# Re-ordering the attention turns of a gated cross-attention kernel on three engines

## The chip, the cores and the metric

The kernel runs on one core of one Trainium2 chip. The metric is the time of one execution on the device, in microseconds (us); the median of three runs of the kernel before is 424.6 us. The work is shared by five engines that run their own instruction streams and meet only at semaphores: TensorE (PE in the profile, its weight loads PEld), VectorE (DVE), ScalarE (ACT), GpSimd (POOL), and SyncE (SP), which issues the DMAs.

## The reference

Eight tiles of 128 tokens by 256 features pass through a gated cross-attention and then a gated expert layer. Cut to what matters here:

```python
# x: (8, 128, 256), ctx: (8, 128, 128); 16 heads of 16
q = ln_heads(layernorm(x) @ Wq + bq)             # layer norm over each head's 16 numbers
k, v = ln_heads(y_main @ Wk + bk), y_main @ Wv + bv
k_dca, v_dca = ln_heads(...), ...                 # the last 16 rows of ctx, own weights
ctx = softmax(q k^T / 4) v + softmax(q k_dca^T / 4) v_dca
x = x + tanh(g0) * (ctx @ Wo + bo)
x = x + tanh(g1) * expert_layer(layernorm(x))     # top-8 of 2048 experts for each of 8 heads
```

The main keys (112) and the last 16 have a softmax of their own, so each head's 128 scores have two maxima and two sums.

## The kernel before, in words

The attention is done for one tile after another; tile t passes through several turns. The function `steps` runs a body `attention(t)` for t = -2 to 8, once on each engine: turns -2 to 1 and 6 to 8 are written out, turns 2 to 5 are a hardware loop. In turn t an engine does parts of up to five tiles: queries, keys and values of t+2, scores of t+1, the softmax of t, sums, projection and residual of t-1, the turning of the normalised x of t-2. Within an engine the order is that in which the code is written; nothing else re-orders it. After the last turn comes the expert stage (`experts`), which the change leaves as it is; it begins on VectorE with `top_keys(0)`, for which TensorE needs `context(7)`, the first expert layers and the similarities.

The parts of the turn that the change and the prediction name, with the lines of the profile:

- TensorE: `queries_keys` (L951 to L953), `turn_prob(t, g)` (eight 128x128 transposes of half g of the probabilities, L945 with output wide), `spread_sums` (L1015), `scores` (L982), `project` (L1024), `values` (L960 to L962), `turn_xn1` (L945, input xn), `turn_qk` (L945, output bank, input area), `context` (L1002, L1005).
- VectorE: `softmax_shift(t, g)` (two maxima L720 and two subtractions L724 for half g), `invert_sums` (L732), `take_context` (L738), `bias_qk` (L690, L692), `residual` (L744), `var_qk` (L698 to L708: a sum and a chain of small steps that find 1/sqrt), `norm_qk` (L712), `stats_x1` (three parts, L751, L756, L758), which before are laid between steps of `var_qk`.
- ScalarE: `exps(t, g)` (L460), `take_qk` (L452 to L454), `take_sums` (L473), `take_prob(t, g)` (copy of the transposed half out of PSUM, L466), `squares` (L441), `take_v` (L434), `take_xn1` (L483), `norm_x1` (L478).
- GpSimd: `copy_v`, `add_bo`, `rstd_x1`. SyncE: `load_tile(t)` (L286 to L288), three DMAs into one x and y buffer, issued once `values(t-1)` is done.

The waits on which the order acts: `scores(t+1)` overwrites the PSUM banks `wide` that hold the transposed probabilities, so it waits for both `take_prob(t, g)`. `context(t)` overwrites `bank[0]`, which holds the projection, so it waits for `residual(t-1)`, and it waits for `take_v(t+2)`. `spread_sums(t-1)` waits for `invert_sums(t-1)`, `take_context(t-1)` for `take_sums(t-1)`, `project(t-1)` for `take_context(t-1)`, and `residual(t-1)` for `project(t-1)`. `turn_qk(t+2)` writes `bank[3]`, which `take_xn1(t-2)` must have emptied.

## Time and profile before

| what | value |
|---|---|
| median of three runs | 424.6 us (422.77 to 425.93) |
| the profiled execution, its own time | 423.27 us |
| its span | 421.6 us |
| granted TensorE clock, mean over the span | 0.96 of full |
| busy: PE, PEld, DVE, ACT, POOL | 347.2, 301.6, 333.3, 219.2, 29.2 us |
| first `softmax_shift` (DVE L720) to the first `top_keys` (DVE L788) | 34.69 to 159.28 us after the start |
| one turn in the hardware loop (turns 4 and 5) | 14.28 us |

Times of single instructions are microseconds from the start of the span. The attention turns fill some 125 us of it, the expert stage the 262 us behind them. A row of the timeline gives start, duration, engine, line, operation, output and inputs, the number of instructions merged and, in brackets, how long the engine was idle before it and whom it waited for. A duration is longer than the distance to the next row's start where an engine overlaps the end of one instruction with the start of the next.

### The profile page before, as it was taken

The page shows a single profiled execution, that of the slowest core. Times are in us where ns is not written, and L with a number is a line of the kernel's source. Part 1 is how long each engine was busy: PE and PEld are TensorE (multiplying, and loading weights), DVE is VectorE, ACT ScalarE, POOL GpSimd, SP SyncE. Part 2 cuts the span into 40 slices and gives each one's busy share as a digit, 9 for nine tenths or more (in the row PEclk, how much of TensorE's full clock was granted, in tenths as well). Part 3 has the DMA queues.
Part 4 walks back from the last instruction along what each step waited for, and adds up shares of the span by engine and source line. Part 5 has one row for each costly group of instructions (what it writes and reads, how often), then busy time and mean ns, then how long its engine had stood idle before and what let it go on. Part 6 is the DMA issues. An engine that isn't in the chain of part 4 may idle for free.

```text
span 421.6 us, 13163 instructions
## 1 busy us (share of the span) xinstructions
PE 347.2 (82%) x5180; PEld 301.6 (72%) x5180; DVE 333.3 (79%) x1160; ACT 219.2 (52%) x468; POOL 29.2 (7%) x62
## 2 busy tenths in 40 slices
PE   0874887987866866847999999999998998993996
PEld 0663666775755755647898898898997997983985
DVE  3748877887786218799979899989989899899570
ACT  1144547646563435635855755746746647643510
POOL 4110111120122013000000000000000000000000
PEclk9969999899999989859999999999999999997999
DMA  7125343000000000225004104105005005005000
GB/s 240 59 68 172 116 131 110 1 19 19 0 2 0 3 0 1 109 96 203 2 3 148 70 2 166 48 0 206 7 0 213 0 0 213 0 2 214 5 14 14
DMA packets 15029, 28.18 MB, mean 67 GB/s; under 512 B 4882, under 2 KB 13332, under 8 KB 13844
## 3 DMA queue, kind: packets, MB, share of 16 engines
q1 hardware_dynamic: 14996, 27.73, 18.9%
q8 instruction: 22, 0.36, 0.4%
q14 instruction: 11, 0.09, 0.1%
HBM read 26.54 MB, written 1.18 MB: 66 GB/s over the span
## 4 chain that ended last, share of the span: by engine, by line
DVE 41%; PE 35%; issue 13%; ACT 8%; DMA 1%; DVEq 1%; SPq 0%; ACTq 0%
PE wide L1181 9%; PE wide L1162 6%; DVE wt_hi L899 6%; PE bank L1024 4%; DVE pick L808 3%; DVE area L864 2%; DVE z_k L875 2%; DVE area L874 2%; PE bank L1162 2%; DVE side_i L834 2%; DVE smax L720 2%; PE bank L1105 2%; PE bank L1190 2%; DVE top_i L792 1%; DVE area L738 1%
## 5 line engine op out<-in xcount | busy, mean ns | idle before, releaser
L1190 PE MATMUL bank<-up_sb,area 128*128 128x256 f32 x256 | 57.2, 382 | 0.7 <-ACT area L581 0.7
L1190 PEld LDWEIGHTS bank<-up_sb,area 128*128 128x128 f32 x256 | 48.0, 190 | 7.0 <-ACT area L581 0.8
L1181 PEld LDWEIGHTS wide<-wt_hi,area 128*128 128x128 bf16 x1536 | 40.4, 96 | 13.0 <-DVE wt_hi L899 8.2
L1181 PE MATMUL wide<-wt_hi,area 128*128 128x32 bf16 x1536 | 41.2, 177 | 8.4 <-DVE wt_hi L899 8.4
L542 ACT ACTIVATE area<-wide 128x512 bf16<-128x512 f32 x72 | 41.0, 599 | 7.7 <-PE wide L1128 5.1
L864 DVE TENSOR_TENSOR area<-lo_hi_k,iota_row 128x2048 bf16<-128x2048 bf16 x32 | 38.8, 1220 | 1.3 <-issue 1.3
L1162 PE MATMUL wide<-area 128*128 128x32 bf16 x1152 | 31.7, 178 | 5.3 <-DVE area L849 5.3
L1162 PEld LDWEIGHTS wide<-area 128*128 128x128 bf16 x1152 | 30.4, 97 | 5.7 <-DVE area L849 5.6
L899 DVE TENSOR_TENSOR wt_hi<-pick_hi,wt_part 64x1024 bf16<-64x1024 bf16 (+1 forms) x54 | 33.8, 626 | 0.7
L460 ACT ACTIVATE area<-area 128x1024 f32<-128x1024 f32 x16 | 17.0, 1065 | 28.0 <-DVE area L724 28.0
L581 ACT ACTIVATE area<-wide 128x512 f32<-128x512 f32 x32 | 19.1, 598 | 20.6 <-PE wide L1181 19.8
L573 ACT ACTIVATE area<-wide 64x256 f32<-64x256 f32 x48 | 18.2, 379 | 15.3 <-PE wide L1162 15.0
L1024 PE MATMUL bank<-wo_sb,area 128*128 128x256 f32 x64 | 16.6, 404 | 10.2 <-DVE area L738 10.2
L1128 PEld LDWEIGHTS wide<-hp_t,down_sb 128*128 128x128 f32 x192 | 23.4, 192 | 1.1
L1128 PE MATMUL wide<-hp_t,down_sb 128*128 (+1 forms) x192 | 24.0, 275 | 0.0
L466 ACT ACTIVATE area<-wide 128x1024 f32<-128x1024 f32 x16 | 16.5, 1031 | 13.4 <-PE wide L945 13.4
L1105 PE MATMUL bank<-h_t,wdown_sb 128*128 128x128 f32 x128 | 18.0, 299 | 5.6 <-DVE y_out L907 3.3
L792 DVE FIND_INDEX8 top_i<-top_v,bank 128x8 uint32<-128x45 f32 x120 | 21.7, 203 | 0.0
L720 DVE TENSOR_REDUCE smax<-wide 128x8 f32<-128x896 f32 (+1 forms) x32 | 20.1, 669 | 2.0 <-PE wide L982 2.0
L1105 PEld LDWEIGHTS bank<-h_t,wdown_sb 128*128 128x128 f32 x128 | 16.8, 212 | 6.6 <-issue 4.1
L1024 PEld LDWEIGHTS bank<-wo_sb,area 128*128 128x128 f32 x64 | 11.8, 194 | 13.4 <-issue 6.5
L724 DVE TENSOR_TENSOR area<-wide,smax 128x896 f32<-128x896 f32 (+1 forms) x32 | 20.6, 685 | 0.9
(167 smaller groups left out, 717.2 us busy)
## 6 DMA issues: line engine op xcount, KB each, us to landing
area<-lo_scratch SPq DMA_DIRECT2D x8, 2048.0 KB, 7.3
up_sb<-up SPq DMA_DIRECT2D x1, 2048.0 KB, 9.3
x<-x SPq DMA_DIRECT2D x1, 1024.0 KB, 5.7
area<-x_t SPq DMA_DIRECT2D x8, 128.0 KB, 2.0
wup_sb<-w_up_t SPq DMA_DIRECT2D x1, 1024.0 KB, 5.0
down_sb<-down_t SPq DMA_DIRECT2D x1, 1024.0 KB, 4.9
out<-y_out SPq DMA_DIRECT2D x8, 128.0 KB, 7.1
area<-w_kv SPq DMA_DIRECT2D x1, 512.0 KB, 4.0
```

Of the source, the lines that this page charges most:

```text
L542: act.activation(z_part[:, part, q, :, :].rearrange("p t c -> p (t c)"), bank[z_bank[q]], ACT.Copy).then_inc(s(("z_top_ready", "z_mid_read ...
L720: last = dve.tensor_reduce(smax[:, side, hs], sc[:, :, c0:c1], X, ALU.max)
L724: last = dve.tensor_tensor(shifted[:, hs, c0:c1], sc[:, :, c0:c1], smax[:, side, hs].unsqueeze(2).broadcast_to([P, HG, c1 - c0]), ALU.subt ...
L792: last = dve.max_index(top_i[:, i, :], top_v[:, i, :], sim)
L864: last = dve.tensor_tensor(pick_k[:, pairs, :].rearrange("p j (r i) -> p j r i", i=2), lo_hi_k[:, 0, pairs, :].unsqueeze(2).broadcast_to([ ...
L899: last = dve.tensor_tensor(wt_hi[rows, part, pairs, side * EC:(side + 1) * EC].rearrange("p j (r i) -> p j r i", i=2), pick_hi[rows, pairs ...
L1024: last = mm(bank[0][:, 0:D], ctx_t[:, r, :], wo_sb[:, r, :], start=r == 0, stop=r == RG - 1)
L1105: last = mm(bank[down_bank(t)][:, 0:P], wdown_sb[:, c, :], h_t[:, c, :], start=c == 0, stop=c == NC - 1)
L1128: last = mm(bank[z_bank[q]].rearrange("p (t c) -> p c t", c=4)[:, c, :], down_sb[:, 4 * q + c, :], hp_t[:, bass.ds(t * P, P)], start=c == ...
L1162: last = mm(bank[gather_bank[q]][:, j * 2 * EC:(j + 1) * 2 * EC].rearrange("p (s q c) -> p s q c", q=4, c=4), pick_r[:, pair, :], z_part[: ...
L1181: last = mm(bank[scatter_bank[q]][:, j * 2 * EC:(j + 1) * 2 * EC], pick_k[:, pair, :], wt_hi[:, part, pair, :], start=part == 0, stop=part ...
L1190: last = mm(bank[2][:, 0:D], wt_e[:, c, :], up_sb[:, c, :], start=c == 0, stop=c == EC - 1)
```

## The change

Only the order inside `attention(t)` changes, on three engines, and the place of two helpers: `take_context` is handed to `var_qk` as the one piece of work done meanwhile, and the three parts of `stats_x1` are no longer laid between its steps but run one after the other at the end of the turn.

```diff
 # ScalarE
             def attention(t):
-                if there(t):
-                    exps(t, 0)
                 if there(t + 1):
                     take_qk(t + 1)
+                if there(t):
+                    exps(t, 0)
+                if there(t):
+                    exps(t, 1)
+                if there(t + 2):
+                    squares(t + 2)
+                if there(t):
+                    take_prob(t, 0)
                 if there(t - 1):
                     take_sums(t - 1)
                 if there(t):
-                    take_prob(t, 0)
-                    exps(t, 1)
-                if there(t + 2):
-                    squares(t + 2)
+                    take_prob(t, 1)
+                if there(t + 2):
+                    take_v(t + 2)
                 if there(t - 2):
                     take_xn1(t - 2)
-                if there(t):
-                    take_prob(t, 1)
-                if there(t + 2):
-                    take_v(t + 2)
 # VectorE, var_qk
-                link(dve.tensor_scalar(qk_var[:, :], qk_ss[:, :], 1.0 / HD, EPS_QK, ALU.mult, ALU.add), lambda: meanwhile(0))
+                link(dve.tensor_scalar(qk_var[:, :], qk_ss[:, :], 1.0 / HD, EPS_QK, ALU.mult, ALU.add))
...
-                link(dve.tensor_scalar(root[:, :].bitcast(i32), qk_bits[:, :], -1.0, float(0x5F3759DF), ALU.mult, ALU.add), lambda: meanwhile(1))
+                link(dve.tensor_scalar(root[:, :].bitcast(i32), qk_bits[:, :], -1.0, float(0x5F3759DF), ALU.mult, ALU.add), meanwhile)
...
-                    if i == 0:
-                        meanwhile(2)
 # VectorE
             def attention(t):
                 if there(t):
                     softmax_shift(t, 0)
+                if there(t):
+                    softmax_shift(t, 1)
+                if there(t + 2):
+                    bias_qk(t + 2)
                 if there(t - 1):
                     invert_sums(t - 1)
-                if there(t):
-                    softmax_shift(t, 1)
-                if there(t - 1):
+                if there(t + 2):
+                    var_qk(t + 2, lambda: take_context(t - 1) if there(t - 1) else None)
+                    norm_qk(t + 2)
+                elif there(t - 1):
                     take_context(t - 1)
-                if there(t + 2):
-                    bias_qk(t + 2)
                 if there(t - 1):
                     residual(t - 1)
-                if there(t + 2):
-                    var_qk(t + 2, lambda part: stats_x1(t - 1, part) if there(t - 1) else None)
-                    norm_qk(t + 2)
-                elif there(t - 1):
                     for part in range(3):
 # TensorE
                 if there(t + 2):
                     queries_keys(t + 2)
+                if there(t):
+                    turn_prob(t, 0)
                 if there(t - 1):
                     spread_sums(t - 1)
                 if there(t):
-                    turn_prob(t, 0)
+                    turn_prob(t, 1)
+                if at(t, -2):
+                    fold_keys()
+                if there(t + 1):
+                    scores(t + 1)
                 if there(t - 1):
                     project(t - 1)
+                if there(t + 2):
+                    values(t + 2)
                 if there(t - 2):
                     turn_xn1(t - 2)
                 if there(t + 2):
-                    values(t + 2)
-                if there(t):
-                    turn_prob(t, 1)
-                if there(t + 1):
-                    scores(t + 1)
+                    turn_qk(t + 2)
                 if there(t):
                     context(t)
-                if at(t, -2):
-                    fold_keys()
-                if there(t + 2):
-                    turn_qk(t + 2)
```

TensorE in the hardware loop, kernel before, from `spread_sums` to `scores`:

```order
L1015 MATMUL bank<-area,spread 128x128 [waits rsum_ready]
L1015 MATMUL bank<-area,spread 128x128 x3
L987 ISA
L945 MATMUL wide<-ident,area 128x128 [waits prob_ready]
L945 MATMUL wide<-ident,area 128x128 x7
L219 REGISTER_ALU [waits ctx_t_ready]
L1024 MATMUL bank<-wo_sb,area 128x256 [waits x1_done]
...
L987 REGISTER_ALU
L945 MATMUL wide<-ident,area 128x128 [waits prob_ready]
L945 MATMUL wide<-ident,area 128x128 x7
...
L982 MATMUL wide<-area 128x256 [waits prob_t_ready]
```

The same stretch of TensorE in the changed kernel (its lines are two lower; L1013 is `spread_sums`, L943 a transpose, L980 `scores`, L1022 `project`, L958 `values`):

```order
L943 MATMUL wide<-ident,area 128x128 [waits prob_ready]
L943 MATMUL wide<-ident,area 128x128 x7
L1013 MATMUL bank<-area,spread 128x128 [waits rsum_ready]
L1013 MATMUL bank<-area,spread 128x128 x3
...
L943 MATMUL wide<-ident,area 128x128 [waits prob_ready]
...
L980 MATMUL wide<-area 128x256 [waits prob_t_ready]
L980 MATMUL wide<-area 128x256 x7
L219 REGISTER_ALU [waits ctx_t_ready]
L1022 MATMUL bank<-wo_sb,area 128x256 [waits x1_done]
L1022 MATMUL bank<-wo_sb,area 128x256 x3
L219 REGISTER_ALU
L958 MATMUL bank<-area 128x256 [waits ctx_t_ready,v_ready]
```

`spread_sums` moved behind the first half of the transposes and in front of the second, and `project` and `values` moved behind `scores`.

VectorE in the hardware loop, kernel before, from the first subtraction (L724) to the residual:

```order
L724 TENSOR_TENSOR area<-wide,smax 128x8x112 [waits prob_ready]
L724 TENSOR_TENSOR area<-wide,smax 128x8x16
...
L732 RECIPROCAL area<-bank 128x128 [waits spread_ps]
L720 TENSOR_REDUCE smax<-wide 128x8 [waits scores_ready]
...
L724 TENSOR_TENSOR area<-wide,smax 128x8x112 [waits prob_ready,dve_step]
L724 TENSOR_TENSOR area<-wide,smax 128x8x16
L738 TENSOR_TENSOR area<-bank,sums_all 128x512 [waits attn_ps,sums_ready]
...
L744 SCALAR_TENSOR_TENSOR x<-bank,gate,x 128x256
L698 TENSOR_REDUCE qk_ss<-area 128x32 [waits qk_sq_ready,x1_done]
```

The same engine in the changed kernel (its lines differ by one: L731 is the reciprocal, L743 the residual):

```order
L723 TENSOR_TENSOR area<-wide,smax 128x8x112 [waits prob_ready,dve_step]
L723 TENSOR_TENSOR area<-wide,smax 128x8x16
...
L731 RECIPROCAL area<-bank 128x128 [waits spread_ps]
L699 TENSOR_REDUCE qk_ss<-area 128x32 [waits qk_sq_ready]
...
L711 TENSOR_TENSOR area<-area,root 128x512 [waits qk_t_ps,dve_step]
...
L743 SCALAR_TENSOR_TENSOR x<-bank,gate,x 128x256
L750 BN_STATS stat<-x 128x6 [waits x1_done]
...
L755 BN_AGGR mv<-stat 128x2 [waits dve_step,rstd1_ready]
...
L757 TENSOR_SCALAR var<-mv 128x1 [waits dve_step]
```

The reciprocal moved behind both halves of the shift (and behind `bias_qk`, in the left-out rows), and the residual with its statistics moved from the middle of the turn to its end.

## Rows read from the trace of the kernel before

**Rows 1.** Timeline of VectorE, turn 4 (hardware loop), 90 to 105 us.
```profile
90.30 1.28 DVE L720 TENSOR_REDUCE smax<-wide 128x8 f32<-128x896 f32 x2
91.72 1.29 DVE L724 TENSOR_TENSOR area<-wide,smax 128x896 f32<-128x896 f32 x2
92.92 0.95 DVE L732 RECIPROCAL area<-bank 128x128 f32<-128x128 f32 x1
...
95.04 1.29 DVE L724 TENSOR_TENSOR area<-wide,smax 128x896 f32<-128x896 f32 x2
...
97.15 0.47 DVE L690 SCALAR_TENSOR_TENSOR area<-bank,xrstd,bqk 128x256 f32<-128x256 f32 x1
97.55 0.41 DVE L692 TENSOR_TENSOR area<-bank,bqk 128x256 f32<-128x256 f32 x1
99.59 0.48 DVE L744 SCALAR_TENSOR_TENSOR x<-bank,gate,x 128x256 f32 x1 [1.63 <-PE bank L1024]
...
104.58 1.28 DVE L720 TENSOR_REDUCE smax<-wide 128x8 f32<-128x896 f32 x2
```

**Rows 2.** Timeline of TensorE, end of turn 3 and turn 4.
```profile
86.10 0.69 PE L962 MATMUL bank<-bv_sb,side_rows 2*128 2x256 f32 x2
86.73 1.09 PE L945 MATMUL wide<-ident,area 128*128 128x128 f32 x8
88.93 1.15 PE L982 MATMUL wide<-area 32*128 32x256 f32 x16 [1.11 <-ACT area L466]
90.01 1.08 PE L1002 MATMUL bank<-area 128*32 128x128 f32 x32
...
94.11 1.05 PE L1015 MATMUL bank<-area,spread 128*128 128x128 f32 x8
95.00 1.04 PE L945 MATMUL wide<-ident,area 128*128 128x128 f32 x8
97.37 1.99 PE L1024 MATMUL bank<-wo_sb,area 128*128 128x256 f32 x8 [1.33 <-DVE area L738]
```

**Rows 3.** Timeline of VectorE, turns 0 and 1 (written out).
```profile
34.69 1.28 DVE L720 TENSOR_REDUCE smax<-wide 128x8 f32<-128x896 f32 x2
...
39.73 0.47 DVE L690 SCALAR_TENSOR_TENSOR area<-bank,xrstd,bqk 128x256 f32<-128x256 f32 x1
...
42.65 0.69 DVE L698 TENSOR_REDUCE qk_ss<-area 128x32 f32<-128x512 f32 x1 [2.11 <-ACT area L441]
...
46.66 1.28 DVE L720 TENSOR_REDUCE smax<-wide 128x8 f32<-128x896 f32 x2
...
60.55 1.28 DVE L720 TENSOR_REDUCE smax<-wide 128x8 f32<-128x896 f32 x2
```

**Rows 4.** Timeline of ScalarE, turn 0: the second exponential.
```profile
41.02 1.08 ACT L460 ACTIVATE area<-area 128x1024 f32<-128x1024 f32 x1
```

**Rows 5.** Timeline of VectorE, turns 6 and 7.
```profile
118.86 1.28 DVE L720 TENSOR_REDUCE smax<-wide 128x8 f32<-128x896 f32 x2
...
127.78 0.48 DVE L744 SCALAR_TENSOR_TENSOR x<-bank,gate,x 128x256 f32<-128x256 f32 x1 [2.17 <-PE bank L1024]
...
129.34 0.15 DVE L758 TENSOR_SCALAR var<-mv 128x1 f32<-128x1 f32 x1
131.17 1.29 DVE L720 TENSOR_REDUCE smax<-wide 128x8 f32<-128x896 f32 x2 [1.67 <-PE wide L982]
```

**Rows 6.** Timeline of TensorE, turn 7: the context.
```profile
142.05 1.08 PE L1002 MATMUL bank<-area 128*32 128x128 f32 x32 [1.21 <-ACT area L466]
```

**Rows 7.** Timeline of SyncE: the last of the three loads of a tile.
```profile
88.00 0.33 SPq L288 DMA_DIRECT2D area<-y_t  x1
```

**Rows 8.** DMA issues of the page: KB each, median us from issue to landing.
```profile
area<-y_t SPq DMA_DIRECT2D x8, 8.0 KB, 1.8
```

**Rows 9.** Timeline of TensorE, end of turn 2: the scores.
```profile
73.67 1.91 PE L982 MATMUL wide<-area 32*128 32x256 f32 x16 [1.11 <-ACT area L466]
```

**Rows 10.** Window of 75 to 77 us; the number behind POOL's is the granted clock.
```profile
75.00:77.00 2.00, 2.00 (x36) 1.39 (x32) 1.57 (x3) 0.00 (x0) 0.00 (x0) 0.50 0.00 0
```

More of the change, by code:

```diff
@@ L486, in attention @@
             def attention(t):
+                if there(t + 1):
+                    take_qk(t + 1)
                 if there(t):
                     exps(t, 0)
-                if there(t + 1):
-                    take_qk(t + 1)
-                if there(t - 1):
-                    take_sums(t - 1)
                 if there(t):
-                    take_prob(t, 0)
                     exps(t, 1)
@@ L497, in attention @@
                     squares(t + 2)
-                if there(t - 2):
-                    take_xn1(t - 2)
+                if there(t):
+                    take_prob(t, 0)
+                if there(t - 1):
+                    take_sums(t - 1)
                 if there(t):
@@ L503, in attention @@
                     take_v(t + 2)
+                if there(t - 2):
+                    take_xn1(t - 2)
                 if at(t, B - 1):
@@ L762, in attention @@
                     softmax_shift(t, 0)
-                if there(t - 1):
-                    invert_sums(t - 1)
                 if there(t):
                     softmax_shift(t, 1)
-                if there(t - 1):
-                    take_context(t - 1)
                 if there(t + 2):
@@ L771, in attention @@
                 if there(t - 1):
-                    residual(t - 1)
+                    invert_sums(t - 1)
                 if there(t + 2):
-                    var_qk(t + 2, lambda part: stats_x1(t - 1, part) if there(t - 1) else None)
+                    var_qk(t + 2, lambda: take_context(t - 1) if there(t - 1) else None)
                     norm_qk(t + 2)
                 elif there(t - 1):
+                    take_context(t - 1)
+                if there(t - 1):
+                    residual(t - 1)
                     for part in range(3):
@@ L1041, in attention @@
                 if there(t):
-                    turn_prob(t, 0)
+                    turn_prob(t, 1)
+                if at(t, -2):
+                    fold_keys()
+                if there(t + 1):
+                    scores(t + 1)
                 if there(t - 1):
                     project(t - 1)
+                if there(t + 2):
+                    values(t + 2)
                 if there(t - 2):
@@ L1047, in attention @@
                 if there(t + 2):
-                    values(t + 2)
-                if there(t):
-                    turn_prob(t, 1)
-                if there(t + 1):
-                    scores(t + 1)
+                    turn_qk(t + 2)
                 if there(t):
                     context(t)
-                if at(t, -2):
-                    fold_keys()
-                if there(t + 2):
-                    turn_qk(t + 2)
                 if at(t, B - 1):
```

## The prediction, on record before the changed kernel ran

> **What bounds the kernel now.** I read the timeline of VectorE first, because that engine is busy most of each attention turn. One turn in the hardware loop lasts 14.28 us, from the start of one first maximum to the next (90.30 to 104.58) [rows 1]. In it VectorE stands idle once for long, 1.63 us ahead of the residual at 99.59, and the releaser is the projection on TensorE [rows 1]. The rest is work in an unbroken row. So VectorE sets the turn, plus one wait. The reader is to see the loop that closes through it: both shifts, the context product, the projection (97.37, 1.99 us), the residual, the chain for 1/sqrt of tile t+2, the next shifts [rows 1, 2].
>
> Then the timeline of TensorE. It waits twice in the same turn: 1.33 us ahead of the projection for VectorE, and 1.11 us ahead of the scores for ScalarE's copy [rows 2]. The scores of the next tile end at 88.93 + 1.15 = 90.08, and VectorE starts on them at 90.30, as soon as it is free: before the change they come just in time. Only in the last turns, where there is no tile t+2 to prepare, does VectorE wait for them (1.67 us) [rows 5].
>
> The intention can be read from the orders: the projection's wait on VectorE shall be covered by the chain for tile t+2, and the scores shall come sooner. Both happen. But two things move onto the path, and they are what the sum is about.
>
> **The change, part by part.** No arithmetic is added or removed; every instruction keeps its shape. I lay out the new turn, from the moment at which VectorE starts the first maximum.
>
> Step 1, the two shifts. The first takes 2.62 us in the loop (90.30 to 92.92) [rows 1]; two together outside it take 5.04 (34.69 to 39.73) [rows 3], so the second is 2.52. Sum 5.14.
>
> Step 2, the bias of tile t+2 now stands in front of the reciprocal: 0.39 + 0.41 = 0.80 (97.15 to 97.55, and 0.41) [rows 1]. Then the reciprocal, 0.95 to its end [rows 1]. Before, the reciprocal came after one shift, at 2.6 us of the turn, and its result was early for TensorE. Now its result stands at 5.14 + 0.80 + 0.95 = 6.89.
>
> Step 3, TensorE. `spread_sums` waits for that reciprocal, and the second half of the transposes is queued behind it on the same engine, although its probabilities are ready at about 6.2 (shifts 5.14 and an exponential of 1.08 [rows 4]). So: hand-over 0.06, `spread_sums` 0.89 (94.11 to 95.00), second transposes to scores 2.20 (86.73 to 88.93, ScalarE's copy in between), scores 1.08 (88.93 to 90.01), and only then the projection, 1.99 [rows 2]. It ends at 6.89 + 0.06 + 0.89 + 2.20 + 1.08 + 1.99 = 13.11.
>
> Step 4, VectorE meanwhile. Its chain for tile t+2, context product included, is some 4 us of work behind the reciprocal, so it is through at about 11.5 and waits for the projection: a wait of about 1.5 us, as long as the one removed. The residual starts 0.23 after the projection's end (97.37 + 1.99 = 99.36 to 99.59) [rows 1, 2].
>
> Step 5, the residual and the three statistics. They now run bare at the end of the turn, each waiting for the one before. The written-out turn 6 shows this form: residual at 127.78, last part at 129.34 [rows 5], so with 0.10 to issue it 1.66 until the next maximum can start. Laid between other steps, they cost less before: the stretch from the reduction to the next maximum was 104.58 - 99.59 - 0.52 = 4.47 with the statistics [rows 1] against 46.66 - 42.65 = 4.01 without [rows 3], a price of 0.46 against now 1.66 - 0.52 = 1.14. The Trainium skill's page "VectorE: DVE Perf Modes", section "The DRAIN you can't avoid", says that in a row of chained VectorE operations the semaphore costs nothing extra, measured on eight copies. By that rule nothing would be lost by undoing the interleaving, and each turn would come out some 0.7 us shorter than by the rows; for three small operations that need each other's result the rows above decide, and I go by them.
>
> The turn is then 13.11 + 0.23 + 1.66 = 15.00 against 14.28: **+0.7 us for each of the four turns of the loop, +2.9**.
>
> What else could be late: TensorE has behind the projection `values`, `turn_xn1`, `turn_qk`, `context` and `queries_keys` before the next bias can run. With a wait of about 1 us for ScalarE's `take_xn1` in front of `turn_qk` (before, that copy had the whole second half of the turn) this second loop is about as long as the first; I allow 0 to 0.3 us a turn for it and take 0. The tile's loads sit between `values` and the next `queries_keys`: the last is issued 1.2 us after `values` ends (86.79 to 88.00) [rows 2, 7] and lands 1.8 later [rows 8], 3.0 in all, where the new order leaves about 3.5 in the loop and 2.4 in turns 0 and 1. I take 0.2 in turn 1.
>
> The turns written out, by the same steps:
> - Turn 0 gains. There are no sums and no projection yet, and `squares` follows a second exponential that starts as soon as its shift is done (about 39.85, as the next row of VectorE starts at 39.73 [rows 3]; it was 41.02 [rows 4]). VectorE's wait of 2.11 us for `squares` [rows 3] shrinks by 1.15.
> - Turn 1: 5.04 + 0.2 + 0.80 + 0.95 + 0.06 + 0.89 + 2.20 + 1.08 + 1.99 + 0.12 + 1.66 = 14.99 against 13.89 (46.66 to 60.55) [rows 3]: +1.1. The hand-over 0.12 is that of the written-out turns.
> - Turn 6 has no tile t+2: the same without bias and without 0.2, 13.99, against 12.31 (118.86 to 131.17) [rows 5]: +1.7. Here VectorE's chain is gone, so nothing is covered and the long way through TensorE is paid in full.
> - Turn 7: `context(7)` waits for the residual of tile 6, which waits for the projection, which waits for sums that ScalarE now copies behind the first transposed half. By the same steps it starts 11.3 us into the turn, against 142.05 - 131.17 = 10.88 [rows 5, 6]: +0.4.
>
> Behind `context(7)` the orders are the same, so the expert stage starts later by the sum and takes as long as before. Sum: -1.15 + 1.1 + 2.9 + 1.7 + 0.4 = **+4.95 us**. The profiled execution took 423.27, so it would be 428.2; the median of the runs shown is 424.6, 1.3 above it. Against that median the forecast is 429.5 us.
>
> **The rivals.**
>
> Rival A, faster: the chain through TensorE isn't the bound, and VectorE runs its own work without a wait. The place is the projection, and the point is whether it ends before VectorE has finished `norm_qk`, at about 11.5 us of the turn; by my steps it ends at 13.1, so 1.6 us would have to be missing from them. Then a turn is 14.28 - 1.63 + 0.7 = 13.35, 0.9 shorter, in turns 1 to 5; with turn 0's 1.15 and nothing lost in turns 6 and 7 this is -5.8, 418.8 us. For it speaks that the long wait is real; against it that each link of the chain has its own row and that they are in program order.
>
> Rival B, no change to be told: the losses are smaller than worked out, because `spread_sums` finds its reciprocal earlier (part of the shifts overlaps) or the statistics are cheaper bare. If the 0.7 of the statistics isn't lost, seven turns give 4.9 back and the sum is about 0: 424.7 us.
>
> Rival C, slower than forecast: TensorE's clock. In this trace the granted clock falls to half of full, 1.2 GHz, around 75 us [rows 10], and the scores then take 1.91 us instead of 1.15 [rows 9, 2]. The engine had waited 1.11 us in front of them. Under the new order TensorE waits in front of `spread_sums`, of the scores and of `turn_qk` in every turn of 15 us. If each of five turns held one such stretch and it cost 0.8 us on the path, it would be 4 more: 433.5 us. The Trainium skill's page "TensorE: Matmul & The Clock Gate", section "What's actually happening", says that the throttled state is the default and that activity releases it; by that rule more idle time in a turn can only bring more of these stretches. The trace shows turns with 2.4 us of such idle time at full clock, so I don't count on it.
>
> **How the numbers follow.** Forecast as worked out (426 to 433): 0.50. Rival B: 0.28. Rival C: 0.12. Rival A: 0.10. A measurement of this kernel can tell about 1% (4.2 us) from no change. The forecast lies just past that bound; of its 0.50 I put 0.40 beyond it and 0.10 within, with Rival C 0.52 beyond, and of Rival B a tenth or so either side. Chances: faster 0.11, within 1% 0.35, slower 0.54. The range takes in rival C, and B down to half of the way to A: 421 to 435 us.
>
> **What would show it.** Right: in the loop, turns of 15.0 us; TensorE idle about 1 us or more in front of `spread_sums`, released by the reciprocal; the projection directly behind the scores without a wait; VectorE idle 1 to 2 us in front of the residual still; residual to next maximum 1.66 us; turn 0 shorter by about 1.1 us; turn 6 about 14 us. Wrong: turns near 13.4 us with VectorE never idle (A), turns of 14.3 us with the statistics packed closer (B), or several windows in the attention stage at half clock (C). A wait of `queries_keys` for its tile would be a cost that I priced at 0.2 us in one turn only.

## The result, and the profile after

The changed kernel took 431.0 us (median of three runs, 429.11 to 434.7) against 424.6: the ratio is 1.018, 95% interval 1.013 to 1.023. It is slower: the whole interval lies above 1, though the difference is below 2%. The forecast of 429.5 lies 1.5 us below the measurement. The profiled execution took 431.0 us against 423.27, which is +7.7, where the steps gave +4.95. The expert stage took as long as before: from the first `top_keys` to the end of the span 262.4 us (429.3 - 166.90) against 262.3 (421.6 - 159.28). So the whole loss is made ahead of it, in the start of the kernel and in the attention turns. Their starts, read as the first maximum of each turn on VectorE, give this table.

| stretch | before | after | difference | predicted |
|---|---|---|---|---|
| start to turn 0 | 34.69 | 36.44 | +1.75 | 0 |
| turn 0 | 11.97 | 10.78 | -1.19 | -1.15 |
| turn 1 | 13.89 | 15.56 | +1.67 | +1.1 |
| turn 2 | 15.08 | 15.38 | +0.30 | +0.7 |
| turn 3 | 14.67 | 15.48 | +0.81 | +0.7 |
| turn 4 | 14.28 | 15.50 | +1.22 | +0.7 |
| turn 5 | 14.28 | 15.21 | +0.93 | +0.7 |
| turn 6 | 12.31 | 14.09 | +1.78 | +1.7 |
| turn 7 to first `top_keys` | 28.11 | 28.46 | +0.35 | +0.4 |
| sum: first `top_keys` | 159.28 | 166.90 | +7.62 | +4.95 |

Without the start the turns give +5.87 where +4.95 was predicted.

Turns 2 and 3 of before hold a stretch at half clock [rows 9, 10], those of after none, so the clean comparison of a loop turn is turns 4 and 5.

The timeline of VectorE, changed kernel, turn 4 and the first part of turn 5 (start, duration, line, operation, output and inputs, count, and in brackets the idle time before it and its releaser):

```profile
93.64 1.29 DVE L719 TENSOR_REDUCE smax<-wide 128x8 f32<-128x896 f32 x2 [0.33 <-issue]
...
98.93 0.48 DVE L691 SCALAR_TENSOR_TENSOR area<-bank,xrstd,bqk 128x256 f32<-128x256 f32 x1
...
99.66 0.95 DVE L731 RECIPROCAL area<-bank 128x128 f32<-128x128 f32 x1
...
107.11 0.48 DVE L743 SCALAR_TENSOR_TENSOR x<-bank,gate,x 128x256 f32 x1 [1.22 <-PE bank L1022]
107.75 0.43 DVE L750 BATCH_NORM_STATS2 stat<-x 128x6 f32 x1 [0.15 <-DVE x L743]
108.44 0.18 DVE L755 BATCH_NORM_AGGREGATE mv<-stat 128x2 f32<-128x6 f32 x1 [0.27 <-DVE stat L750]
108.66 0.15 DVE L757 TENSOR_SCALAR var<-mv 128x1 f32<-128x1 f32 x1
109.14 1.29 DVE L719 TENSOR_REDUCE smax<-wide 128x8 f32<-128x896 f32 x2 [0.32 <-issue]
...
114.44 0.48 DVE L691 SCALAR_TENSOR_TENSOR area<-bank,xrstd,bqk 128x256 f32<-128x256 f32 x1
...
115.17 0.95 DVE L731 RECIPROCAL area<-bank 128x128 f32<-128x128 f32 x1
```

The wait for the projection is still there: 1.22 us where it was 1.63 [rows 1]. It now stands at the end of the turn, and behind it come the residual and its statistics with nothing between them. The row at 109.14 has a gap that the rows of before don't have: 0.32 us of "issue" ahead of the first maximum, time in which the engine waits for nothing that the profile shows.

TensorE in the same turn:

```profile
100.66 1.16 PE L1013 MATMUL bank<-area,spread 128*128 128x128 f32 x8 [1.10 <-DVE area L731]
101.66 1.04 PE L943 MATMUL wide<-ident,area 128*128 128x128 f32 x8
103.81 1.15 PE L980 MATMUL wide<-area 32*128 32x256 f32 x16 [1.11 <-ACT area L466]
104.89 1.99 PE L1022 MATMUL bank<-wo_sb,area 128*128 128x256 f32 x8
...
108.30 0.44 PE L943 MATMUL bank<-ident,xn 128*128 128x128 f32 x2
109.76 0.63 PE L943 MATMUL bank<-ident,area 128*128 128x128 f32 x4 [1.03 <-ACT xn_t L483]
...
112.20 1.13 PE L949 MATMUL bank<-area 128*128 128x256 f32 x4
...
116.17 1.16 PE L1013 MATMUL bank<-area,spread 128*128 128x128 f32 x8 [1.10 <-DVE area L731]
```

Here the reader sees two ways round. `spread_sums` waits 1.10 us for the reciprocal, and behind it second transposes, scores and projection follow in a row, with only ScalarE's copy in between: that is the loop of the forecast, closed through the residual. The other goes on from the projection (104.89) to `values`, `turn_xn1`, 1.03 us of wait for ScalarE's `take_xn1`, `turn_qk`, `context`, `queries_keys` (112.20), the bias on VectorE (114.44) and the reciprocal (115.17), back to `spread_sums` (116.17). It is as long as the turn, 15.51 us. So is every way round in a loop that repeats itself; which of the two has slack can't be read from these rows, and e3, e5 and e6 were run to tell.

The start of the kernel on TensorE, changed kernel:

```profile
17.63 3.65 PE L1076 MATMUL wide<-keys_sb,area 64*128 64x45 f32 x32
...
23.21 1.22 PE L960 MATMUL bank<-bv_sb,side_rows 2*128 2x256 f32 x2
...
27.10 2.08 PE L949 MATMUL bank<-area 128*128 128x256 f32 x4 [1.63 <-DMA area<-y_t]
```

and SyncE's queue, the first and the last of the three loads of tile 1:

```profile
24.46 0.33 SPq L286 DMA_DIRECT2D area<-x_t  x1
...
25.30 0.43 SPq L288 DMA_DIRECT2D area<-y_t  x1
```

`fold_keys` (L1076) now stands ahead of `values(0)`. The loads wait for `values(0)`, and so do the queries and keys of tile 1 for the loads: 1.63 us.

TensorE in turn 7:

```profile
142.18 1.69 PE L943 MATMUL wide<-ident,area 128*128 128x128 f32 x8 [2.82 <-ACT area L460]
144.48 2.08 PE L1013 MATMUL bank<-area,spread 128*128 128x128 f32 x8 [0.60 <-DVE area L731]
...
151.32 1.08 PE L1000 MATMUL bank<-area 128*32 128x128 f32 x32 [0.47 <-issue]
```

and the windows of that stretch (stretch, its length, busy time of PE, PEld, DVE, ACT and POOL, then the granted clock, DMA share and GB/s):

```profile
140.00:142.00 2.00, 0.00 (x0) 0.00 (x0) 2.00 (x4) 1.19 (x2) 0.87 (x2) 1.00 0.00 0
...
144.00:146.00 2.00, 1.52 (x7) 1.52 (x8) 0.42 (x1) 1.56 (x2) 0.00 (x0) 0.50 0.00 0
146.00:148.00 2.00, 2.00 (x11) 1.89 (x11) 0.69 (x1) 0.60 (x1) 0.00 (x0) 0.50 0.00 0
```

TensorE idles for 2.82 us and is then granted 0.50 of its clock, 1.2 GHz. `context(7)` comes 12.88 us into the turn (151.32 - 138.44) where 11.3 was forecast and 10.88 measured before [rows 5, 6]. Before, TensorE ran at full clock up to the context, and the half clock fell into the stretch behind it, which took 17.23 us to the first `top_keys` against 15.58 now. The two almost cancel. The granted clock of before was 0.61 from 152 to 154 us and 0.54 from 154 to 156, and its projection of the last tile took 2.70 us there instead of 1.99.

### The profile page after: what moved, and what is told of

It reads as the page before. It is cut to its first block, busy times and chain, and to the rows that moved or that the text cites. A ratio compares the mean times of both kernels' runs of the same rounds, so it can differ in the third digit from the quotient of the medians.

```text
span 429.3 us, 13151 instructions
## 1 busy us (share of the span) xinstructions
PE 353.6 (82%) x5165; PEld 304.9 (71%) x5180; DVE 334.3 (78%) x1160; ACT 220.0 (51%) x468; POOL 29.0 (7%) x62
## 4 chain that ended last, share of the span: by engine, by line
PE 39%; DVE 38%; issue 13%; ACT 6%; DMA 1%; DVEq 1%; SPq 1%; ACTq 0%
PE wide L1179 9%; PE wide L1160 6%; DVE wt_hi L897 6%; PE bank L1022 4%; DVE smax L719 3%; DVE pick L806 3%; DVE area L862 2%; DVE z_k L873 2%; DVE area L872 2%; PE bank L1013 2%; PE bank L1160 2%; DVE side_i L832 2%; ACT area L466 2%; PE wide L980 2%; PE bank L1188 2%
## 5 line engine op out<-in xcount | busy, mean ns | idle before, releaser
L897 DVE TENSOR_TENSOR wt_hi<-pick_hi,wt_part 64x1024 bf16<-64x1024 bf16 (+1 forms) x54 | 33.8, 626 | 0.7
L582 ACT ACTIVATE area<-wide 128x512 f32<-128x512 f32 x32 | 19.1, 598 | 20.6 <-PE wide L1179 19.7
L574 ACT ACTIVATE area<-wide 64x256 f32<-64x256 f32 x48 | 18.2, 379 | 15.5 <-PE wide L1160 15.2
L434 ACT ACTIVATE area<-bank,side_mask 128x256 f32<-128x256 f32 (+1 forms) x16 | 6.7, 471 | 34.2 <-PE bank L960 34.2
L943 PE MATMUL wide<-ident,area 128*128 128x128 f32 x128 | 18.4, 290 | 5.2 <-ACT area L460 5.1
L723 DVE TENSOR_TENSOR area<-wide,smax 128x896 f32<-128x896 f32 (+1 forms) x32 | 20.6, 686 | 0.9
L943 PEld LDWEIGHTS wide<-ident,area 128*128 128x128 f32 x128 | 15.6, 150 | 7.0 <-ACT area L460 6.6
```

The lines of the kernel that those rows point to most:

```text
L723: last = dve.tensor_tensor(shifted[:, hs, c0:c1], sc[:, :, c0:c1], smax[:, side, hs].unsqueeze(2).broadcast_to([P, HG, c1 - c0]), ALU.subt ...
L897: last = dve.tensor_tensor(wt_hi[rows, part, pairs, side * EC:(side + 1) * EC].rearrange("p j (r i) -> p j r i", i=2), pick_hi[rows, pairs ...
L943: return pe.transpose(to, what, ident[:, :])
```

## The experiments

Each ratio is against the kernel before, run on the same chip in the same rounds, with its 95% interval. Each diff moves calls within `attention(t)`.

### e1: the keys of the expert stage folded behind the values

```diff
 # TensorE, changed kernel
-                if at(t, -2):
-                    fold_keys()
...
                 if there(t + 2):
                     values(t + 2)
+                if at(t, -2):
+                    fold_keys()
```

> The changed kernel with one part undone: in turn -2 TensorE does values(0) ahead of fold_keys, so that the loads of tile 1 start earlier. Theory 1 (the later loads of tile 1 cost the 1.75 us by which the first maximum starts later, 36.44 against 34.69): the first maximum back at about 34.7, every later turn as in the changed kernel (15.5 us in the loop), total about 1.7 us less, 429.3. Rival (the first turns have slack, or the shift came from run to run differences of the loads): the first maximum stays at about 36.4 and the time at 431.

Measured: 430.42 us, ratio 1.016 (1.010 to 1.021). Turn 0 starts at 34.01 instead of 36.44, turns of the loop unchanged (91.22 to 106.72 is 15.50). The start is won back in the profiled execution. But the median is within the spread of the changed kernel, and four of the other experiments, which leave `fold_keys` ahead of `values(0)`, start turn 0 at 33.8 to 34.9 us too. In them `fold_keys` takes 2.0 to 2.2 us; in the changed kernel and in e6 it takes 3.65, turn 0 starts at 36.4 and 36.6, and the queries and keys of tile 1 wait for their load. So the order alone doesn't cost the 1.75 us. It takes the order and slow matmuls in that stretch: the new order puts `fold_keys` on the path to the loads, and matmuls of half-clock length there make it long. e1 by itself can't tell the two apart, since its `fold_keys` was fast as well (1.99 us); the comparison over all traces does. That it falls there in some executions and not in others was seen; why was not tested.

### e2: the reciprocal between the two shifts again

```diff
 # VectorE, changed kernel
                     softmax_shift(t, 0)
+                if there(t - 1):
+                    invert_sums(t - 1)
...
-                if there(t - 1):
-                    invert_sums(t - 1)
 # TensorE
-                if there(t):
-                    turn_prob(t, 0)
                 if there(t - 1):
                     spread_sums(t - 1)
+                if there(t):
+                    turn_prob(t, 0)
```

> The changed kernel with the reciprocal back between the two shifts and spread_sums back in front of the first transposes; the projection stays behind the scores. Theory 1 (the late reciprocal holds the second transposes): the second exponential ends at 6.0 + 1.1, transposes at 7.1, scores 9.3, projection 10.4 to 12.4, residual 12.6 and 2.0 to the next maximum: a turn of 14.7 instead of 15.5, five turns, about -4: 427 us. Rival (only the projection's place counts): turns stay at 15.5 and the time at 431. Second rival (TensorE's own row of work, with its wait for take_xn1, is the second bound): not below 14.2 a turn.

Measured: 448.16 us, ratio 1.056 (1.049 to 1.064). A miss by 21 us, and in the other direction. The timeline of VectorE in one loop turn of e2:

```profile
104.29 0.96 DVE L731 RECIPROCAL area<-bank 128x128 f32<-128x128 f32 x1 [2.46 <-PE bank L1003]
...
117.72 0.48 DVE L743 SCALAR_TENSOR_TENSOR x<-bank,gate,x 128x256 f32 x1 [3.64 <-PE bank L1022]
119.74 1.29 DVE L719 TENSOR_REDUCE smax<-wide 128x8 f32<-128x896 f32 x2 [0.32 <-issue]
```

and that of TensorE:

```profile
102.20 1.96 PE L1003 MATMUL bank<-area,sum_ones 128*32 128x128 f32 x32
...
108.85 1.09 PE L943 MATMUL wide<-ident,area 128*128 128x128 f32 x8 [0.89 <-ACT area L460]
111.69 2.09 PE L980 MATMUL wide<-area 32*128 32x256 f32 x16 [1.74 <-ACT area L466]
113.70 3.78 PE L1022 MATMUL bank<-wo_sb,area 128*128 128x256 f32 x8
```

I had overlooked where the sums come from. The reciprocal reads what `context` (L1003) writes, and the changed kernel does `context` behind projection, values and `turn_xn1`. One shift into the turn it isn't there yet, and VectorE stops with the second half of its shift queued behind. In the one loop turn of e2 that ran at full clock this stop is short:

```profile
67.66 0.96 DVE L731 RECIPROCAL area<-bank 128x128 f32<-128x128 f32 x1 [0.41 <-PE bank L1003]
```

The 2.46 us of the turn above are for the larger part the second thing, the clock: the rows of `context` there take 1.75 (L1000, 100.70 to 102.45) and 1.96 us instead of 1.08 and 1.06. The windows of e2:

```profile
110.00:114.00 4.00, 2.31 (x17) 1.51 (x18) 3.52 (x15) 1.63 (x3) 0.00 (x0) 0.65 0.00 0
114.00:118.00 4.00, 4.00 (x10) 3.19 (x10) 0.36 (x2) 0.00 (x0) 0.00 (x0) 0.50 0.00 0
```

The granted clock falls after the idle times of 0.89 and 1.74 us, and the projection takes 3.78 us instead of 1.99, the scores 2.09 instead of 1.15. Such a stretch is there in turn 1 (56 to 64 us) and in every turn from 3 to 5; turns 4 and 5 hold a second one around `context`. The turn that ran at full clock (64.54 to 80.41) lasted 15.9 us, those with half-clock stretches 18.7 to 20.6. So the order costs 0.4 to 0.5 us a turn over the changed kernel (15.87 against 15.38 in turn 2 and 15.50 in turn 4), and the clock 3 to 5. The forecast of 14.7 was missed at full clock too. This is what the Trainium skill's page "TensorE: Matmul & The Clock Gate", section "What's actually happening", would lead one to fear: throttled is the default and activity lifts it. Here the trace agrees. The start of the changed kernel doesn't fit it: from 14 to 33 us TensorE is busy for 17.37 of 19 us, and its rows keep the durations of half clock until 32.84 us; no run here explains that. In the turns of the changed kernel, with single waits of 1.0 to 1.2 us, the clock stayed at 1.00 from 46 to 138 us.

### e3: the projection ahead of the scores

```diff
 # TensorE, changed kernel
-                if there(t + 1):
-                    scores(t + 1)
                 if there(t - 1):
                     project(t - 1)
+                if there(t + 1):
+                    scores(t + 1)
```

> The changed kernel with the projection back in front of the scores (behind the second transposes); the late reciprocal stays. Theory 1 (the turn is one chain that ends reciprocal, transposes, scores, projection, residual, statistics): the projection now fills TensorE's wait for ScalarE's copy and ends near 10.9 us of the turn, VectorE finds it done after norm_qk, and the turn is VectorE's own work, 13.7 us; with about -1.5 in turn 6 the time is about 421. Rival (the reciprocal's place is the cause by itself, the projection's doesn't count): turns stay near 15.5, or at best at 15, and the time at 429 to 431.

Measured: 428.85 us, ratio 1.010 (1.004 to 1.016), 8 us above what was expected. Turns 3 and 4 take 15.13 and 15.27; turn 5 holds a half-clock stretch (0.50 from 108 to 110 us) and takes 16.58. Taken as the only loop, the one of the forecast would now be 1.8 us shorter. It won only some 0.3, and VectorE says what ends last instead:

```profile
81.11 0.48 DVE L691 SCALAR_TENSOR_TENSOR area<-bank,xrstd,bqk 128x256 f32<-128x256 f32 x1 [1.00 <-PE bank L951]
...
87.98 0.48 DVE L743 SCALAR_TENSOR_TENSOR x<-bank,gate,x 128x256 f32 x1
```

The residual has no wait any more. The bias waits 1.00 us for `queries_keys`. That is the second loop.

### e5 and e6: the second loop shortened, with and without e3

```diff
 # TensorE: turn_xn1 ahead of values (e5 on top of e3, e6 on the changed kernel)
-                if there(t + 2):
-                    values(t + 2)
                 if there(t - 2):
                     turn_xn1(t - 2)
                 if there(t + 2):
+                    values(t + 2)
+                if there(t + 2):
                     turn_qk(t + 2)
 # ScalarE
-                if there(t + 2):
-                    take_v(t + 2)
                 if there(t - 2):
                     take_xn1(t - 2)
+                if there(t + 2):
+                    take_v(t + 2)
```

> The kernel of e3_proj (projection in front of the scores) with turn_xn1 also in front of values, and ScalarE's take_xn1 in front of take_v. Theory 2 (there is a second loop, through TensorE: scores, values, turn_xn1, the wait of 1.03 us for take_xn1, turn_qk, context, queries_keys, bias, reciprocal, spread_sums; it set e3_proj's turn of 15.27 us, in which VectorE waited 1.15 for queries_keys): the wait of 1.03 goes, some 0.3 of it comes back as context's wait for take_v, the turn is 14.5 and the time about 425. Rival (VectorE's own work with the bare statistics sets the turn): it stays at 15.2.

> The changed kernel with only turn_xn1 in front of values and take_xn1 in front of take_v. Theory 1 with theory 2 (both loops of the changed kernel are nearly equal, the one through projection, residual and statistics is 15.35, the one through turn_qk and queries_keys 15.50): the turn falls by 0.15 to 15.35 and no further, total within 1 us of 431. Rival (the second loop alone is the cause): the turn falls by 0.7, to 14.8, and the time to 427.

Measured, e5: 426.33 us, ratio 1.006 (1.002 to 1.010), turn 4 14.61 (89.53 to 104.14) and turn 5 14.24. Measured, e6: 432.41 us, ratio 1.019 (1.013 to 1.025), turns 3 and 4 15.35 each. With the same edit turn 4 shrinks by 0.66 where the first loop is short (e5 against e3's 15.27) and by 0.15 where it is not (e6 against 15.50). VectorE in e6:

```profile
94.29 1.29 DVE L719 TENSOR_REDUCE smax<-wide 128x8 f32<-128x896 f32 x2 [0.34 <-issue]
...
99.44 0.48 DVE L691 SCALAR_TENSOR_TENSOR area<-bank,xrstd,bqk 128x256 f32<-128x256 f32 x1
...
107.61 0.48 DVE L743 SCALAR_TENSOR_TENSOR x<-bank,gate,x 128x256 f32 x1 [1.22 <-PE bank L1022]
...
109.64 1.09 DVE L719 TENSOR_REDUCE smax<-wide 128x8 f32<-128x896 f32 x1 [0.33 <-issue]
```

The bias now starts 5.15 us into the turn, right behind the two shifts as the forecast had it, instead of 5.29. So the changed kernel has two loops of nearly one length, 15.35 and 15.50, and the longer one, which I had taken at nothing, decides by 0.15. The total of e6 doesn't show that gain. Its start has the slow `fold_keys`, as the changed kernel's has, and its turn 2 takes 15.86 us instead of 15.38. The last load of the tile took 2.7 us to land there instead of 1.9, and the queries and keys wait for it:

```profile
66.47 1.12 PE L949 MATMUL bank<-area 128*128 128x256 f32 x4 [0.85 <-DMA area<-y_t]
```

In turn 2 this is not the edit's doing: the loads are issued at the same place of the turn in both kernels, and e3 (0.40 us), e7 (0.46) and e5 (1.10, in a turn of 15.89 us) wait there too. But in the loop, where the edit takes the wait for `take_xn1` away, a wait for the load comes up as well, 0.37 us in e5's turn 3 (14.80 us) and 0.29 in e6's turn 5. The way from `values` through the load behind it to the next `queries_keys` is a third loop with next to no slack. Why some loads took longer was not looked into.

### e7: the reciprocal ahead of the bias

```diff
 # VectorE, changed kernel
-                if there(t + 2):
-                    bias_qk(t + 2)
                 if there(t - 1):
                     invert_sums(t - 1)
+                if there(t + 2):
+                    bias_qk(t + 2)
```

> The changed kernel with the reciprocal in front of the bias of tile t+2, still behind both shifts. Theory 1 (reciprocal, spread_sums, second transposes, scores, projection, residual, statistics is one chain): spread_sums starts 0.8 us earlier in the turn, and bias and queries_keys fall out of the loop: a turn of 14.6 to 14.7 instead of 15.5, total about 427. Rival (TensorE's own row of work, with its wait for take_xn1, sets the turn): 15.3 or more and 430.

Measured: 429.49 us, ratio 1.018 (1.011 to 1.025), loop turn 15.08 (89.48 to 104.56): 0.42 less than 15.50, half of the expected gain. ScalarE in that turn:

```profile
96.24 0.63 ACT L441 ACTIVATE area<-area 128x512 f32<-128x512 f32 x1 [0.44 <-DVE area L693]
96.77 1.01 ACT L466 ACTIVATE area<-wide 128x1024 f32<-128x1024 f32 x1
...
98.15 1.02 ACT L466 ACTIVATE area<-wide 128x1024 f32<-128x1024 f32 x1
```

`squares` waits 0.44 us for the later bias and pushes both copies and `take_sums` behind it. The second copy starts at 98.15, though its transposes had ended at 97.66 (96.62 + 1.04), and the scores wait 1.57 us for it, not 1.11. Three engines are in step within half a microsecond of each other, and taking time from one of them brings up the next.

### e4: the statistics bare, on the kernel before

```diff
 # VectorE, kernel before
-                    var_qk(t + 2, lambda part: stats_x1(t - 1, part) if there(t - 1) else None)
+                    var_qk(t + 2)
                     norm_qk(t + 2)
-                elif there(t - 1):
+                if there(t - 1):
                     for part in range(3):
```

> The kernel before with one part of the change alone: the three statistics are no longer laid between the steps of the root but run one after the other at the end of the turn; the residual stays where it was. Theory 1 (bare, they cost 1.14 instead of 0.46 us, and in the hardware loop another 0.35, because VectorE's loop branch is no longer covered): turns of 15.3 in the loop instead of 14.28, +0.7 in turn 1, together +4.8: 429.4 us. Rival (chained operations cost nothing extra beyond their own time): turns of 14.3 and no change, 424.6 us.

Measured: 427.07 us, ratio 1.008 (1.005 to 1.012), which is +2.9 between medians where +4.8 was expected. The loop turn is 15.21 us (91.22 to 106.43) against 14.28, so +0.93 by this edit alone. The end of the turn in e4:

```profile
105.05 0.42 DVE L749 BATCH_NORM_STATS2 stat<-x 128x6 f32 x1
105.74 0.18 DVE L754 BATCH_NORM_AGGREGATE mv<-stat 128x2 f32<-128x6 f32 x1 [0.27 <-DVE stat L749]
105.95 0.15 DVE L756 TENSOR_SCALAR var<-mv 128x1 f32<-128x1 f32 x1
106.43 1.09 DVE L718 TENSOR_REDUCE smax<-wide 128x8 f32<-128x896 f32 x1 [0.32 <-issue]
```

0.32 of the 0.93 is the gap in front of the maximum. It stands at the ends of the turns of the hardware loop, not in the written-out turns 1 and 6, and not where `norm_qk` (0.69 us long) is the last step of the body as before: there the maximum starts 0.61 us after it, in its shadow. I read it as the loop's own jump, covered by a long last instruction and not by one of 0.15 us; no run tests that by itself. The other 0.61 is the price of the bare chain, forecast as 0.68. Turn 5, which has no gap behind it, confirms the split: 14.91 us against 14.28, +0.63. The Trainium skill's page "VectorE: DVE Perf Modes", section "The DRAIN you can't avoid", says of eight equal copies that a semaphore behind each costs nothing extra. Carried over to these three small operations, that would make the bare chain free. The trace does not agree: the row of the aggregate shows 0.27 us of idle time released by the statistics before it. The measurement decides.

### b2 and b3: the residual's wait filled, on the kernel before

```diff
 # b2, on the kernel before. ScalarE
-                    exps(t, 1)
                 if there(t + 2):
                     squares(t + 2)
+                if there(t):
+                    exps(t, 1)
 # VectorE: the sum of squares (a function of its own, sum_qk) ahead of the residual
                     bias_qk(t + 2)
+                if there(t + 2):
+                    sum_qk(t + 2)
                 if there(t - 1):
                     residual(t - 1)
 # b3, on b2. TensorE
-                if there(t + 2):
-                    values(t + 2)
                 if there(t):
                     turn_prob(t, 1)
+                if there(t + 2):
+                    values(t + 2)
```

> The kernel before with the smallest form of the change's idea: only the reduction of var_qk moves in front of the residual, and on ScalarE squares goes in front of the second exponential so that the reduction finds its input; statistics stay between the steps. Theory 1 (VectorE's 1.63 us of waiting for the projection is the only slack of the turn, and covering 0.7 us of it costs nothing as long as no chain through TensorE grows): turns of 13.6 instead of 14.28 in the loop, 0.7 less in turn 1, total about 3.5 less, 421. Rival (the granted clock or TensorE's loop takes it back): 424 or more.

> The kernel of b2_res_sq with, on TensorE, the second transposes also in front of values. Theory 1 (in b2_res_sq VectorE waits 0.47 us for the scores, because values stands between the projection and the second transposes, and TensorE waits 1.11 us for ScalarE's copy with nothing to do): values now fills that wait, the scores come about 1.1 us earlier, VectorE never waits for them, and the loop's turn is 13.65 instead of 14.12 (14.28 before); five turns against before give -3.2: a ratio of 0.992 or 420 us. Rival (the load of the next tile, which starts only after values, or context's wait for take_v takes it back): 14.1 a turn and no change from 422.

Measured, b2: 422.2 us, ratio 1.000 (0.996 to 1.004), loop turn 14.12 where 13.6 was expected. VectorE's wait for the projection shrank to 0.25 us, and one of 0.47 to 0.49 for the scores came up in its place, which fits the reading of [rows 1, 2] that the scores come just in time. Measured, b3: 420.64 us against 422.59, ratio 0.993 (0.990 to 0.996), loop turn 13.56 (87.77 to 101.33), as expected. VectorE in that turn:

```profile
96.12 0.69 DVE L698 TENSOR_REDUCE qk_ss<-area 128x32 f32<-128x512 f32 x1 [0.70 <-ACT area L441]
97.05 0.48 DVE L746 SCALAR_TENSOR_TENSOR x<-bank,gate,x 128x256 f32 x1 [0.25 <-PE bank L1028]
...
101.33 1.08 DVE L722 TENSOR_REDUCE smax<-wide 128x8 f32<-128x896 f32 x1
```

The wait of 1.63 us for the projection is down to 0.25, because a step that VectorE had to do anyway stands in it; it costs a new wait of 0.70 us for `squares`. The wait for the scores, left over in b2, is gone with TensorE's edit. It is the one version here that is faster than the kernel before, by 0.7%, with its interval clear of 1.

## Why the prediction was right, and where it was off

**The mechanism held.** The forecast said: the chain reciprocal, `spread_sums`, second transposes, scores, projection, residual sets the turn, and the wait on the projection comes back at its end. The rows show `spread_sums` waiting 1.10 us for the reciprocal, the projection without a wait behind the scores, and 1.22 us in front of the residual. Rival A (turns near 13.4) and rival B (14.3) are both out by the turns of 15.2 to 15.5. But the chain doesn't set the turn alone: a second loop, taken at nothing, is 0.15 us longer.

**Steps 1 to 4, 13.34 us with the residual's hand-over.** Measured 13.47 (93.64 to 107.11). The items: bias at 5.29 instead of 5.14, bias to reciprocal 0.73 instead of 0.80, reciprocal to `spread_sums` 1.00 (1.01 forecast), to the transposes 1.00 instead of 0.89, to the scores 2.15 instead of 2.20, to the projection 1.08 and to the residual 2.22 as forecast. Step 4 had VectorE through with its chain at about 11.5; `norm_qk` ended at 12.25 (105.20 + 0.69 - 93.64), since the work behind the reciprocal is 4.6 us and not 4, and `take_context` waited 0.72 us for ScalarE's `take_sums`. So the wait in front of the residual was 1.22 and not about 1.5, which changed nothing in the turn.

**Step 5, mis-sized.** Residual to next maximum was put at 1.66 and is 2.03. The number was taken from a written-out turn [rows 5], and the gap of 0.32 exists only in the loop. e4 shows it apart from the rest. This is the larger part of the 0.5 us by which a loop turn is longer than the 15.00 forecast.

**The second loop, taken at 0.** "I allow 0 to 0.3 us a turn for it and take 0": it is 0.15 in the loop (e6: 15.35 without it), inside the allowance. In turn 1 it shows as a wait of 0.49 us of the bias for `queries_keys`, and that turn is +1.67 where +1.1 was forecast: 0.38 of the 0.57 too much is ahead of the bias (5.62 us into the turn, 5.24 forecast), the rest is spread over the links behind it. The load that I charged there with 0.2 was not what VectorE waited for: `queries_keys` followed `context` without a wait.

**Turns 0, 6.** -1.19 against -1.15, and +1.78 against +1.7: the right mechanisms and sizes.

**Turn 7.** +0.35 against +0.4, but not by the step I gave. The context came 1.6 us later than forecast, at half clock, and the stretch behind it was shorter by as much because it ran at full clock this time. That the number came out is luck. Where the half clock falls goes with the order, though: e1, e3, e5, e6 and e7 have it in turn 7 ahead of the context too, and the kernel before, e4, b2 and b3 only behind it.

**The start, missed.** I said nothing of `fold_keys`, which the diff moves ahead of `values(0)` and so ahead of the loads of tile 1. This gave +1.75 in the profiled execution. By e1 and the other starts it is a cost of some executions only. The wait for a load, priced at 0.2 us in turn 1, came here instead, with 1.63 us.

**The sum.** Of +2.67 us that the steps lacked, 1.75 is the start, 0.57 turn 1, 0.36 turns 2 to 5 together (where before had its own half-clock stretch, which made the difference smaller), and -0.01 the rest. Between medians the difference is 6.4. How much of that the start makes isn't known, since it differs from execution to execution. Rival C, a half-clock stretch in each turn, was not what happened to the changed kernel: one such stretch is seen at the start, by the durations, one in turn 0 (0.68 from 36 to 38 us, 0.50 from 38 to 40), which left that turn as long as forecast, and one in turn 7. But e2 shows that this kernel was not far from it.

**Which part costs.** Bare statistics alone, on the kernel before, cost 0.93 us a loop turn and 2.9 us between medians (e4). TensorE's order, scores ahead of projection and `turn_xn1` behind `values` (with ScalarE's `take_xn1` behind `take_v`), costs 0.89 in the changed kernel (15.50 against e5's 14.61). The reciprocal behind the bias costs 0.42 there by itself (e7). Such costs don't simply add up, since each edit stops at the next loop. If the first two did, they would be 1.82, and as the turn grew by 1.22 only, the rest of the change would gain some 0.6 a turn; that is an estimate, and no run shows that part alone. The gain it was open to, the 1.63 us of wait, is partly there in e5, where VectorE's residual no longer waits, and is used up by the statistics and a wait of 0.48 for `queries_keys`.

## What to carry to other kernels

When an order is changed on several engines in step, lay out every loop that closes through them, not only the one that bounds the kernel now: here the two were 0.15 us apart, and each repair of one (e3, e5, e7, b2) stopped at the next. A wait is filled best with a step that is already there and whose input is nearly ready, while the waited-for chain stays where it is (b3); pushing the waited-for work itself behind a wait of its own moves the loss on. Look at what stands last in a hardware loop's body, and at what feeds an instruction that you move ahead (e2).

## What the runs showed of the hardware that was not expected

- A short last instruction on VectorE leaves 0.32 to 0.36 us in front of the first instruction of the next pass of a hardware loop, in every kernel here that ends its body with the statistics, and none where a step of 0.69 us ends it.
- The granted clock can fall in each turn of a loop: e2 stood at 0.74 on average from 90 to 150 us, and a loss of 0.4 us in the order became one of 3 to 5.
- The clock in the records isn't always what the durations say. At the start of the changed kernel it reads 1.00 while `fold_keys` takes 3.65 us (1.99 in e1) and the `queries_keys` of tile 1 2.08 (1.13 in the loop):

```profile
26.00:30.00 4.00, 2.90 (x7) 2.36 (x8) 0.00 (x0) 2.00 (x6) 0.74 (x2) 1.00 0.45 132
```

The durations were taken as the truth here, since both levels have rows of their own.
